# Block boundaries of a two-layer conditioned transformer: order of projection tiles, updates and modulation rows, and the inversion of the softmax sums

### Which function is being tuned?

```python
mod = silu(c) @ w_ada + b_ada           # block 1: c @ ada_w.T + ada_b
shift_msa, scale_msa, gate_msa, shift_mlp, scale_mlp, gate_mlp = split(mod, 6)
h = norm(x) * (1 + scale_msa) + shift_msa
q, k, v = heads(h @ w_qkv)              # block 1: q and k RMS-normed, rotated
attn = softmax(q @ k.T * hd ** -0.5)
x = x + gate_msa * (merge(attn @ v) @ w_proj + b_proj)
h2 = norm(x) * (1 + scale_mlp) + shift_mlp
m = gelu(h2 @ w_fc1 + b_fc1) @ w_fc2 + b_fc2   # block 1: silu(h2@w1.T)*(h2@w3.T)@w2.T
x = x + gate_mlp * m
```

### Which lines change?

In stages 0 and 2, the projection of tile 2 starts only after tiles 0 and 1 are complete, where before the first three chunks of tiles 0, 1 and 2 were made ahead. VectorE now makes the update of every tile whole, in stage 0 too (GpSimd added tiles 0 and 2), and measures a tile before it updates the next. The copy of a modulation row is a step of its own (`mod_copy`), and `row` has two buffers, so that a copy waits for the row two before to be picked. The counts of `occupy` go from 14, 12 and 10 in stages 0, 1 and 2 to 3, 5 and 3. The finish of the statistics in block 0 has one small GpSimd operation less. The sums of a group are transposed on VectorE in 32x32 blocks, inverted as 128x16, and transposed back with a broadcast; ScalarE no longer copies them.

```diff
@@ tail, stage 1 and the others
-        rows = [("mod_rows", l, shift, b), ("mod_rows", l, scale, b + 1), ("mod_rows", l, gate_of, b + 1)]
-        outs = [("mod_out", l, shift, b + 2), ("mod_out", l, scale, b), ("mod_out", l, gate_of, b + 3)]
+        rows = [("mod_rows", l, j, b + i) for i, j in enumerate((shift, scale, gate_of))]
+        copies = [("mod_copy", *r[1:]) for r in rows]
+        outs = [("mod_out", l, shift, b + 3), ("mod_out", l, scale, b), ("mod_out", l, gate_of, b + 1)]
         if stage == 1:
...
-                 product[3], apply[1], stats[2], turn[1], update[3], apply[2], turn[2], rows[0], rows[1], outs[0], stats[3],
-                 ("occupy", 3, b), outs[1], apply[3], ("occupy", 2, b + 1), rows[2], ("occupy", 2, b), turn[3], outs[2],
-                 ("occupy", 5, b + 1)]
+                 product[3], apply[1], stats[2], turn[1], rows[0], rows[1], update[3], stats[3], apply[2], copies[0], turn[2],
+                 outs[0], copies[1], rows[2], outs[1], copies[2], ("occupy", 2, b + 2), apply[3], turn[3], outs[2],
+                 ("occupy", 3, b)]
         else:
-            s = [*product, update[0], update[1], stats[0], update[2], stats[1], rows[0], update[3], apply[0], rows[1],
-                 outs[0], stats[2], ("occupy", 3, b), turn[0], apply[1], outs[1], stats[3],
-                 ("occupy", 6 if stage == 0 else 2, b + 1), turn[1], apply[2], apply[3],
-                 rows[2], turn[2], ("occupy", 1, b), turn[3], outs[2], ("occupy", 4, b + 1)]
+            s = [*product, update[0], stats[0], update[1], stats[1], update[2], apply[0], copies[0], turn[0], rows[0], rows[1],
+                 stats[2], update[3], apply[1], turn[1], outs[0], copies[1], apply[2], stats[3], turn[2], outs[1], rows[2],
+                 copies[2], apply[3], turn[3], outs[2], ("occupy", 3, b + 2)]
@@ projection
-        part, final = ([("proj", l, t, *chunks) for t in range(TT)] for chunks in ((0, DC - 1), (DC - 1, DC)))
-        s += tail(2 * l, part[0:3] + final[0:1] + part[3:4] + final[1:])
+        s += tail(2 * l, [("proj", l, 0, 0, DC - 1), ("proj", l, 1, 0, DC - 1), ("proj", l, 0, DC - 1, DC),
+                          ("proj", l, 1, DC - 1, DC), ("proj", l, 2, 0, DC), ("proj", l, 3, 0, DC)])
@@ ScalarE: copy of a modulation row, copy of the sums
-                    if n:
-                        act.wait_ge(*mod_picked.at(mods_in_order[n - 1]))
+                    if n >= 2:
+                        act.wait_ge(*mod_picked.at(mods_in_order[n - 2]))
                     act.wait_ge(*mod_filled.at((l, j)))
-                    act.activation(row[:], bank[b], ACT.Copy).then_inc(*mod_copied.post((l, j)))
+                    act.activation(row_of(l, j), bank[b], ACT.Copy).then_inc(*mod_copied.post((l, j)))
...
-                    if s_copy(g):
-                        act.wait_ge(*summed.at((l, g, TT - 1)))
-                        act.activation(full[:, 0, :], bank[S_BANK], ACT.Copy).then_inc(*s_copied.post((l, g)))
@@ VectorE: inverse of the sums
-                    l, g, i = step[1:]
-                    cols = slice(i * N // 2, (i + 1) * N // 2)
...
-                    dve.reciprocal(full[:, 0, cols], full[:, 0, cols] if s_copy(g) else bank[S_BANK][:, cols]
-                                   ).then_inc(*inverse.post((l, g, i)))
+                    l, g = step[1:]
...
+                    dve.transpose(full[:, 0, :], bank[S_BANK]).then_inc(*sums_turned.post((l, g)))
+                    dve.drain()
+                    dve.reciprocal(sum_inverse[:], full[:, 0, 0:N:HD])
+                    dve.drain()
+                    dve.transpose(full[:, 0, :].rearrange("p (b q) -> p b q", q=HD),
+                                  sum_inverse[:].unsqueeze(2).to_broadcast([P, HEADS, HD])
+                                  ).then_inc(*inverse.post((l, g)))
@@ VectorE: update
-                    if adder(s, t) == "dve":
-                        dve.drain()
-                        dve.tensor_tensor(x[:, t, :], x[:, t, :], fulls[t], ALU.add
-                                          ).then_inc(*x_done["dve"].post((s, t)))
+                    dve.drain()
+                    dve.tensor_tensor(x[:, t, :], x[:, t, :], fulls[t], ALU.add).then_inc(*x_done.post((s, t)))
@@ GpSimd: finish of the statistics, update
-                    if s < 2:
-                        pool.tensor_scalar(offset[:, t:t + 1], mv[:, t, 0:1], -1.0, None, ALU.mult)
                     ins = inverse_root(rstd[:, t:t + 1], mv[:, t, 1:2], EPS[s // 2])
                     if s < 2:
                         pool.drain()
-                        ins = pool.tensor_tensor(offset[:, t:t + 1], offset[:, t:t + 1], rstd[:, t:t + 1], ALU.mult)
+                        ins = pool.tensor_scalar(offset[:, t:t + 1], mv[:, t, 0:1], rstd[:, t:t + 1], -1.0, ALU.mult,
+                                                 ALU.mult)
...
-                elif kind == "update" and adder(*step[1:]) == "pool":
-                    s, t = step[1:]
-                    pool.wait_ge(*acc_read.at((s, t)))
-                    pool.tensor_tensor(x[:, t, :], x[:, t, :], fulls[t], ALU.add
-                                       ).then_inc(*x_done["pool"].post((s, t)))
```

More of the change, by code:

```diff
@@ L157, in schedule @@
     s += [("stats", 0, t) for t in range(TT)]
-    s += [("mod_rows", 0, SHIFT_MSA, 4)] + [("apply", 0, t) for t in range(TT)]
-    s += [("turn", 0, 0), ("mod_out", 0, SHIFT_MSA, 6), ("turn", 0, 1), ("mod_rows", 0, SCALE_MSA, 5), ("turn", 0, 2),
+    s += [("mod_rows", 0, SHIFT_MSA, 4), ("mod_copy", 0, SHIFT_MSA, 4)] + [("apply", 0, t) for t in range(TT)]
+    s += [("turn", 0, 0), ("mod_out", 0, SHIFT_MSA, 6), ("turn", 0, 1), ("mod_rows", 0, SCALE_MSA, 5), ("mod_copy", 0, SCALE_MSA, 5), ("turn", 0, 2),
           ("split", ("qk", 0, 0), "dve", "dve", "pool"), ("mod_out", 0, SCALE_MSA, 7), ("turn", 0, 3), ("occupy", 13, 4)]
@@ L171, in schedule @@
                   v(0), maximum(1, 2), v(1), maximum(1, 3), v(2), ("rows", l, 1, next(ring)),
-                  ("exp_table", l), ("mod_rows", l, GATE_MSA, 2), v(3), ("mod_out", l, GATE_MSA, 3), ("gate", l, GATE_MSA),
+                  ("exp_table", l), ("mod_rows", l, GATE_MSA, 2), ("mod_copy", l, GATE_MSA, 2), v(3), ("mod_out", l, GATE_MSA, 3), ("gate", l, GATE_MSA),
                   ("bias", 0), ("bias_in", 1)]
@@ L223, in schedule @@
                 if g:
-                    s += [[("o_copy", l, g - 1), ("inverse", l, g - 1, 0)], [("inverse", l, g - 1, 1), ("scale", l, g - 1)],
+                    s += [[("o_copy", l, g - 1), ("inverse", l, g - 1)], [("scale", l, g - 1)],
                           [], [("o_split", l, g - 1)]][kt]
@@ L227, in schedule @@
         s += [("values", l, NG - 1, TT - 1), ("sums", l, NG - 1, TT - 1), ("o_copy", l, NG - 1)]
-        s += [("inverse", l, NG - 1, 0), ("inverse", l, NG - 1, 1), ("scale", l, NG - 1), ("o_split", l, NG - 1)]
-        part, final = ([("proj", l, t, *chunks) for t in range(TT)] for chunks in ((0, DC - 1), (DC - 1, DC)))
-        s += tail(2 * l, part[0:3] + final[0:1] + part[3:4] + final[1:])
+        s += [("inverse", l, NG - 1), ("scale", l, NG - 1), ("o_split", l, NG - 1)]
+        s += tail(2 * l, [("proj", l, 0, 0, DC - 1), ("proj", l, 1, 0, DC - 1), ("proj", l, 0, DC - 1, DC),
+                          ("proj", l, 1, DC - 1, DC), ("proj", l, 2, 0, DC), ("proj", l, 3, 0, DC)])
         if l == 0:
@@ L343, in build_program @@
         cond_wide = sb("cond_wide", [P, 2, DC, HD])
-        row = sb("row", [P, D])
+        row = sb("row", [P, 2, D])
         b_ada = sb("b_ada", [P, 2, 6, DC])
@@ L351, in build_program @@
         rstd, offset = sb("rstd", [P, TT]), sb("offset", [P, TT])
+        sum_inverse = sb("sum_inverse", [P, HEADS])
         row_max = sb("row_max", [P, 2, GH, TT])
@@ L360, in build_program @@
         ssum, sinv = sb("ssum", [P, 2 * TT, HEADS]), sb("sinv", [P, 2 * TT, HEADS])
-        swapped = sb("swapped", [P, N])
         psum = ctx.enter_context(nc.psum_tensor("psum", [P, 8, 512], F32))
@@ L385, in build_program @@
                                                        signal("o_high_done"))
-        s_copied = signal("s_copied")
         activated, sines = signal("activated"), signal("sines")
@@ L394, in build_program @@
                                                      signal("inverse"))
+        sums_turned = signal("sums_turned")
         o_ready = {"dve": signal("o_ready_dve"), "pool": signal("o_ready_pool")}
@@ L397, in build_program @@
         acc_read, hid_ready, gated = signal("acc_read"), signal("hid_ready"), signal("gated")
-        x_done = {who: signal(f"x_done_{who}") for who in ("pool", "dve")}
+        x_done = signal("x_done")
         sum_ready, reduced, trig_ready = signal("sum_ready"), signal("reduced"), signal("trig_ready")
@@ L485, in o_engine @@
             return "dve" if g == NG - 1 else "pool"
-        def s_copy(g):
-            return g < NG - 1
         def o_before(l, g):
@@ L508, in rope @@
```

(55 more changed lines are left out.)

### What did one profiled run look like?

How to read it: one execution, slowest core, us unless ns; L and a number is a source line. 1 busy time by engine, 2 the same in 40 slices (tenths; PEclk the granted TensorE clock), 3 DMA queues, 4 the chain that set the end, 5 groups by cost and what they waited for, 6 DMA issues and landing times.

```text
span 487.6 us, 6177 instructions; the slowest of 8 cores (483.9 to 487.6 us)
## 1 busy us (share of the span) xinstructions
PE 454.2 (93%) x2286; PEld 301.4 (62%) x2286; DVE 291.3 (60%) x345; ACT 203.3 (42%) x332; POOL 126.4 (26%) x134
## 2 busy tenths in 40 slices
PE   1889999999998999999989997989999989999996
PEld 0667664333475888888847764433336668888874
DVE  2367845769764855553436878768775566614225
ACT  2261135578426632522355234456683564102000
POOL 6430005023232700200145789631622200000000
PEclk9999999999997999999999999689999999999999
DMA  7959922544407093243052043364622334300002
GB/s 223 282 128 247 209 52 77 130 101 120 173 11 250 0 266 123 88 139 121 0 181 90 9 112 68 84 137 162 136 89 87 128 131 143 117 0 0 1 0 86
DMA packets 30759, 54.87 MB, mean 113 GB/s; under 512 B 3637, under 2 KB 4917, under 8 KB 30730
## 3 DMA queue, kind: packets, MB, share of 16 engines
q1 hardware_dynamic: 29722, 54.40, 39.3%
q10 hardware_dynamic: 1008, 0.08, 0.2%
HBM read 40.71 MB, written 1.05 MB: 86 GB/s over the span
## 4 chain that ended last, share of the span: by engine, by line
PE 60%; issue 16%; DVE 7%; POOL 5%; ACT 4%; DMA 3%; POOLq 3%; DVEq 1%; SPq 1%; ACTq 0%
PE psum L616 10%; PE psum L617 9%; PE psum L618 9%; PE psum L759 6%; PE psum L767 5%; PE psum L749 4%; PE psum L731 4%; DMA raw<-in_qk 3%; PE psum L629 3%; PE psum L630 3%; PE psum L631 3%; POOL sinv L1151 2%; DVE row_max L1085 2%; POOLq L1150 2%; ACT probs L937 2%
## 5 line engine op out<-in xcount | busy, mean ns | idle before, releaser
L1085 DVE TENSOR_REDUCE row_max<-psum 128x2 f32<-128x1024 f32 x64 | 75.0, 1215 | 17.9 <-PE psum L731 17.9
L937 ACT ACTIVATE probs<-psum 128x512 f32<-128x512 f32 x128 | 66.1, 604 | 38.5 <-PE psum L749 38.5
L616 PE MATMUL psum<-h_high,w_high 128*128 128x512 f32 (+1 forms) x184 | 74.2, 403 | 4.4 <-DVE h_low L1061 4.4
L617 PE MATMUL psum<-h_low,w_high 128*128 128x512 f32 (+1 forms) x184 | 73.0, 397 | 0.0
L618 PE MATMUL psum<-h_high,w_low 128*128 128x512 f32 (+1 forms) x184 | 72.7, 395 | 0.0
L616 PEld LDWEIGHTS psum<-h_high,w_high 128*128 128x128 f32 (+1 forms) x184 | 34.9, 190 | 15.6 <-issue 5.8
L629 PE MATMUL psum<-stacks,qk 128*128 128x512 f32 (+1 forms) x108 | 42.3, 392 | 0.2 <-DVE stacks L472 0.2
L630 PE MATMUL psum<-stacks,qk 128*128 128x512 f32 (+1 forms) x108 | 42.1, 390 | 0.0
L631 PE MATMUL psum<-stacks,qk 128*128 128x512 f32 (+1 forms) x108 | 42.0, 389 | 0.0
L749 PE MATMUL psum<-stacks 98*128 98x512 f32 x128 | 40.6, 437 | 0.3 <-DVE row_max L1085 0.2
L472 DVE TENSOR_TENSOR w_low<-raw,w_high 128x2048 fp32r<-128x2048 f32 (+2 forms) x16 | 38.1, 2385 | 4.5 <-ACT w_high L460 3.9
(11 more groups left out here) (133 smaller groups left out, 749.7 us busy)
## 6 DMA issues: line engine op xcount, KB each, us to landing
raw<-in_mod SPq DMA_DIRECT2D x12, 1024.0 KB, 5.4
stacks<-qk SPq DMA_DIRECT2D x96, 128.0 KB, 2.6
raw<-in_a SPq DMA_DIRECT2D x6, 1024.0 KB, 6.1
raw<-in_down SPq DMA_DIRECT2D x6, 1024.0 KB, 6.7
raw<-in_qk SPq DMA_DIRECT2D x4, 1024.0 KB, 12.8
raw<-in_v SPq DMA_DIRECT2D x2, 1024.0 KB, 7.4
raw<-in_proj SPq DMA_DIRECT2D x2, 1024.0 KB, 7.9
raw<-in_g SPq DMA_DIRECT2D x2, 1024.0 KB, 5.7
```

The costliest lines, as they stand in the source:

```text
L616: pe.matmul(target, sh, mh, start=(i == 0), stop=False)
L617: pe.matmul(target, sh, ml, start=False, stop=False)
L937: act.activation(probs[:, kt % 2, h, :], bank[b], ACT.Exp, scale=SCALE).then_inc(*exped.post((l, g, kt, h)))
L1085: dve.tensor_reduce(row_max[:, g % 2, heads, qt], psum[:, b:b + 2, :], AX.X, ALU.max).then_inc(*max_read.post((l, g, qt, pair)))
```

### How long did it take before?

| what | value |
|---|---|
| time, median of 3 (lowest to highest) | 489.26 us (488.79 to 489.82) |
| profiled execution: its time, span of its slowest core | 489.39 us, 487.6 us |
| busy, share of span: TensorE, VectorE, ScalarE, GpSimd | 93%, 60%, 42%, 26% |
| boundary 0, 128 to 156 us: TensorE busy, granted clock | 25.76 of 28 us, 0.88 |
| boundary 1, 232 to 250 us: TensorE busy, granted clock | 17.22 of 18 us, 1.00 |
| boundary 2, 370 to 394 us: TensorE busy, granted clock | 22.27 of 24 us, 1.00 |
| attention, 80 to 128 us: TensorE, VectorE busy | 47.09, 36.40 of 48 us |
| attention, 322 to 370 us: TensorE, VectorE busy | 46.33, 35.55 of 48 us |
| one projection matmul, 128x512 | 0.23 us |

### Faster or slower?

About level: a run takes 0.42% less time than it did.

The changed kernel takes 487.77 us (median of 10 runs, 486.36 to 488.62), the kernel before 489.6 us (10 runs, 488.67 to 490.59). The ratio is 0.9958, with a 95% interval of 0.9944 to 0.9971: about 2 us faster, a small gain but clear of noise.

A forecast was written before the change was run, and what follows sets the result against it. TensorE was taken to bound the large products and attention, latency the boundaries. Gains of 5, 3, 0.5 and 0.5 us summed to 9, less 2 for ordered queues, giving 482.0 us, 8 times in 10 within 477.5 to 487.5.

The forecast's parts named there:

- The waits of tiles behind rows' copies and picks: Whole kernel: 2 us taken off the 9 us sum, for ordered queues where a tile waits behind a row's copy or pick.
- boundary 2 (attention of block 1 to its MLP): Last scaling at 385.1 us instead of 388.17, from update 1.4, square 0.8, GpSimd 1.2 after the last projection: 3 us gained.
- Boundary 0 (block 0): Next product at about 152 us instead of 157.00, with VectorE updating and measuring tile by tile: 5 us gained.
- The 19.4 us from the first update to the next product: Boundary 0 before the change: first update starts at 137.56 us, next product at 157.00.
- the 5 of the forecast: Boundary 0: last projected tile at about 141.5 us, VectorE done at about 145, then GpSimd 1.6 before the last scaling.
- half clock behind shorter boundaries: All three boundaries: fewer filler transposes may lower the clock, next products at half speed, 491 us; slower given 0.10.
- Boundary 1: Already ran tile by tile; fewer idle transposes and the second row buffer give about 0.5 us.
- The inversion: Attention sums: 15 us of VectorE time saved in all, but TensorE hardly waited there, so 0.5 us counted.
- an estimate of 1.6: Attention: inversion time per group in us, down from 2 x 1.75, eight times.

### Why was the prediction wrong: boundary 2 lengthened, and boundary 0 gave half?

The forecast was 482.0 us within 477.5 to 487.5, 7.3 us below the 489.26 us of before; the changed kernel took 487.77 us, ratio 0.9958, a gain of 2 us. Two steps failed. The waits of tiles behind rows' copies and picks in the engines' own orders were put at 2 us and cost 4.3. And TensorE's own work for the modulation rows was left out of the path at boundary 2, which was added up as update, square, GpSimd and scaling of the last tile with its turn right behind.

**Main cause: boundary 2 (attention of block 1 to its MLP) was forecast 3 us shorter and became 1.8 us longer.** From the last projection matmul to the next product it took 10.57 us before and 12.34 after (medians of 8 cores). The forecast added durations tile by tile: update 1.4, square 0.8, GpSimd 1.2, and put the last scaling 3.4 us behind the last projection. It came 8.2 us behind it (6.8 before), because ScalarE, which squares and scales the tiles there, stood 3.25 us and then 2.12 us at copies of modulation rows that TensorE had not yet made, with ready tiles behind them. Moving those copies behind the ready work (and the square of tile 3 ahead of the scaling of tile 2) brought the boundary to 10.07 us and the kernel to a ratio of 0.9903; putting the whole boundary back as before gave 10.41 us and 0.9899. These are 2.7 and 2.9 us less than the changed kernel (0.9958 of 489.6 us), so this boundary cost more than the change gained in all.

The Trainium skill, page "PSUM — Partial Sum Buffer", section "Engine vs sequencer instructions", says that the queues of ScalarE, VectorE and GpSimd are strictly first in, first out. By that rule a wait at the head holds all that stands behind it, and the traces agree: a square whose tile was ready at 372.77 us started at 376.04, right behind the copy that had waited.

**Even without those waits the 3 us were not there.** The forecast amounts to a boundary of 7.5 us (10.57 less 3.07); with the copies moved it took 10.07. In that run the last scaling ended at 378.4 us, but TensorE turned the tile only at 380.2, as it was still making the third modulation row: 1.8 of the missing 2.6 us. From the last projection to the end of that turn it was busy 6.69 of 6.96 us, and in the kernel before, up to the end of the same turn, 7.76 of 7.81 us (core 2, fillers included). So at this boundary TensorE's own queue was a second limit right behind the latency of the tiles. This is read from the traces; no run moved or shortened these matmuls.

**Boundary 0 (block 0) was forecast 5 us shorter with its projections; it gave 2.7.** Of these 2.7, 0.5 stand in the projections, where the new inversion gives 0.7 by itself and their new order takes 0.2 back. Two steps missed. The 19.4 us from the first update to the next product were read from the chain of one core, the slowest, whose clock was at half for 6.8 us from 146.4 us: its boundary took 14.6 us, the median core's 13.8. (The product's first matmul was at 155.78 us, not 157.00; as the modulation was taken from the same rows, that alone changes no gain.) And the last scaling was put some 5 us behind the last projection matmul but came 7.6 behind it (138.3 and 145.94 us on core 0), because VectorE waited 1.84 us for a picked row before it measured tile 3, and ScalarE 2.71 us at a row's copy ahead of its scaling; the two ended within 0.2 us of each other, and which weighs more was not separated. With the measuring ahead of that wait, and the copies behind the scaling they held up, boundary 0 took 9.6 us instead of 11.6, and the last scaling came 5.5 us behind the last projection (140.37 and 145.87 us on core 0), close to the 5 of the forecast. The chain of tiles was thus sized well at boundary 0, and the waits in it were not. The 2 us taken off for waits in ordered queues were the right reason at too small a size: the orders cost 2.3 us at boundary 2 and 2.0 at boundary 0, by these runs, 4.3 together.

**The clock.** The forecast kept half clock behind shorter boundaries as the way to a slower kernel, at 491 us. At the boundaries the fewer fillers are not the cause: the kernel with later copies keeps 3 fillers and runs boundary 2 in 10.07 us on every core, and at boundary 0 the clock fell to half on 4 of 8 cores with 3 fillers and on 5 of 8 with the 14 of before. But the clock took a share elsewhere, in the profiled execution. Where TensorE waits 2 us for the rotated q of block 1, 7 of 8 cores went to half clock for 3.4 us, 2 of 8 before; that stretch took 48.8 us instead of 47.3. That is not chance of one execution: the kernel with later copies fell there on 7 of 8 cores, the one with boundary 2 put back on all 8, but the one with the inversion alone on 1 and the one with both boundaries reordered on 3. The wait was no longer than before (1.99 us, and 2.10), so what brought the falls stays open. In turn 4 cores of before had fallen to half in attention 1, which cost them about 1.8 us each, and one after. The slowest core sets the time, and that of the changed kernel (486.0 us, the median core 483.1) was one that fell at boundaries 0 and 2 and in attention 1. When 24 fillers instead of 14 stood ahead of that wait, the stretch fell to 47.2 us and the kernel still took 489.37 us (ratio 0.998); in its profiled execution 4 cores fell inside the long boundary 2 (14.3 to 14.8 us).

What the engine did before such a fall is in the trace of core 0 of the changed kernel: from 272.0 to 275.6 us TensorE was busy 1.61 us, and right behind that the granted clock is at half, that is 1.2 of 2.4 GHz (the first figure behind the span is TensorE's busy time, the sixth the granted clock):

```profile
272.00:275.60 3.60, 1.61 (x16) 1.40 (x14) 2.94 (x6) 0.31 (x1) 0.26 (x1) 1.00 0.00 0
275.80:279.20 3.40, 3.40 (x9) 2.63 (x9) 1.88 (x3) 1.73 (x4) 3.17 (x3) 0.50 0.25 54
```

**What held.** Boundary 1 was forecast 0.5 us shorter and gave 0.7 (11.00 to 10.28). The inversion was put at 0.5 us on the path: alone it gave 0.72 and 0.39 us behind the last groups and a ratio of 0.9982, 0.9 us. It takes 0.72 + 0.25 + 0.71 = 1.7 us per group for 3.5, against an estimate of 1.6, and attention did not get faster for it (57.80 to 57.72 us), since TensorE was busy 47.09 of 48 us there. The Trainium skill, page "VectorE: DVE Perf Modes", section "The three transpose paths", says that VectorE's transpose turns 32x32 blocks each for itself; that is what lets one column of each block, turned, hold all of the block's sums, which stood repeated over 32 rows, and the trace prices such a pass over 128x512 at 0.71 us, as much as an addition of that size (0.69).

### What carries over to other kernels?

A sum of durations along the tiles is a lower bound of a boundary at best. Add up TensorE's own instructions between the last projection and the last turn too, and take the longer of the two sums; then write each engine's own order beside it, and for each entry that waits for another engine ask what stands ready behind it. A copy split off as a step of its own can be placed freely, but in these runs it held the boundary up wherever it stood ahead of ready work; the same applies to any small step that waits for TensorE, such as a bias added to a picked row. Compare a stretch over all cores before its length is put into a forecast, as the slowest core's chain may hold a fall of the clock that the others did not have, and take its end from the first matmul of the product and not from the last row of the chain.

### What did the runs show of the hardware?

VectorE's reciprocal costs about five times as much per element as an addition, and a transpose about as much as an addition: 1.75 us for 128x256 and 0.25 us for 128x16, where an addition of 128x512 took 0.69 us and a transpose 0.71. Two transposes and a small reciprocal (1.7 us) are thus half the price of the large one (3.5).

A fall of the granted clock that is avoided at one wait need not make the kernel faster: with 24 fillers instead of 14 ahead of a wait of 2 us no core fell behind it, but falls came in boundary 2 on 4 of 8 cores where there had been 1, at 2.0 to 2.5 us each. This is one profiled execution of each kernel, and that the one brought the other is not shown.

A wait of the same length does not settle whether the clock falls: behind 2.10 us of waiting it stayed full on one core, behind 1.99 us it went to half on another.
